# Output projection of a cross-attention from split fp32r operands, with the normalisation ahead of the split of x

**Trace summary.** One profiled execution on the slowest core, in us unless ns is written; L12 is line 12 of the kernel. 1 busy time (PEld: TensorE's weight loads), 2 busy tenths in 40 slices (PEclk: granted clock), 3 DMA queues, 4 the chain that ended last, 5 costly groups with the idle time before them and its releaser, 6 DMA issues.

```text
span 1918.6 us, 37631 instructions
## 1 busy us (share of the span) xinstructions
PE 1742.0 (91%) x13506; PEld 1408.8 (73%) x13507; DVE 982.5 (51%) x2157; ACT 856.0 (45%) x1485; POOL 1059.2 (55%) x787
## 2 busy tenths in 40 slices
PE   6999999999999999999999972999999999999990
PEld 5677667667777667767766751988999899898880
DVE  3555566566566566566656673234323342433425
ACT  3444445445555454444544450345344453544420
POOL 2354555554555465455455462567565585766764
PEclk9999999999999999999999985999999999999995
DMA  5221222223123123123122033345344364544545
GB/s 201 80 62 38 91 80 70 69 69 95 44 69 99 39 69 103 36 77 95 58 81 69 14 115 130 127 156 194 134 157 143 125 205 167 186 159 147 194 119 180
DMA packets 103422, 208.37 MB, mean 109 GB/s; under 512 B 11344, under 2 KB 62224, under 8 KB 102652
## 3 DMA queue, kind: packets, MB, share of 16 engines
q1 hardware_dynamic: 90364, 173.96, 28.1%
q0 software_dynamic: 10880, 28.34, 4.8%
q10 hardware_dynamic: 2048, 4.33, 0.7%
HBM read 149.03 MB, written 57.54 MB: 108 GB/s over the span
## 4 chain that ended last, share of the span: by engine, by line
PE 78%; DVE 9%; issue 6%; ACT 5%; DMA 2%; POOL 1%; DVEq 0%; POOLq 0%; ACTq 0%; SPq 0%
PE ph L1368 17%; PE py L1381 6%; PE py L1380 6%; PE py L1382 6%; PE pa L372 5%; PE psc L474 5%; PE pa L374 4%; PE pa L373 4%; PE pa L364 4%; PE pt L509 4%; PE po L489 3%; PE pa L365 3%; PE pa L366 3%; PE pt L422 2%; ACT prob L682 2%
## 5 line engine op out<-in xcount | busy, mean ns | idle before, releaser
L1530 POOL TENSOR_TENSOR wl<-wraw,wh 128x1024 fp32r<-128x1024 f32 x172 | 409.0, 2398 | 172.7 <-ACT wh L1410 168.2
L1465 DVE CAST hh<-ph 128x384 fp32r<-128x384 f32 x176 | 98.2, 558 | 406.5 <-ACT ph L1425 406.5
L1081 POOL TENSOR_TENSOR acc<-prob 122x800 f32<-122x800 f32 x64 | 121.8, 1902 | 305.9 <-ACT prob L682 304.5
L682 ACT ACTIVATE prob<-prob,mkey 122x400 f32<-122x400 f32 x384 | 217.2, 619 | 113.8 <-DVE prob L810 113.8
L1368 PE MATMUL ph<-xh,wh 128*128 128x384 f32 (+1 forms) x704 | 224.4, 319 | 10.9 <-issue 10.9
L1425 ACT ACTIVATE ph<-ph,b 128x384 f32<-128x384 f32 x176 | 97.6, 554 | 301.8 <-PE ph L1368 301.6
L810 DVE TENSOR_TENSOR prob<-psc,shift 122x400 f32<-122x400 f32 x256 | 134.9, 569 | 178.2 <-PE psc L474 177.8
L1368 PE MATMUL ph<-xh,wl 128*128 128x384 f32 (+1 forms) x704 | 224.1, 318 | 0.0
L1368 PE MATMUL ph<-xl,wh 128*128 128x384 f32 (+1 forms) x704 | 223.5, 317 | 0.0
L364 PE MATMUL pa<-ch,wkh 128*128 128x366 f32 x512 | 193.0, 377 | 32.6 <-DVE kl L820 19.1
L1380 PE MATMUL py<-wh,hh 128*128 128x512 f32 x464 | 183.4, 395 | 2.6 <-DVE hl L1467 2.6
(11 more groups left out here) (183 smaller groups left out, 3959.7 us busy)
## 6 DMA issues: line engine op xcount, KB each, us to landing
wraw<-in_W SPq DMA_DIRECT2D x176, 512.0 KB, 4.4
expert_slots<-zero SPq DMA_DIRECT2D x32, 1024.0 KB, 9.7
craw<-in_ctx SPq DMA_DIRECT2D x16, 732.0 KB, 5.5
craw<-in_ctx SPq DMA_DIRECT2D x16, 712.0 KB, 5.4
xr<-expert_slots SPq DMA_DIRECT2D x10, 768.0 KB
expert_slots<-y POOLq DMA_DIRECT2D x7, 768.0 KB, 4.0
xn<-in_x SPq DMA_DIRECT2D x16, 200.0 KB
x<-in_x SPq DMA_DIRECT2D x16, 200.0 KB
```

What stands on the lines that cost most here:

```text
L682: act.activation(prob[0:KT, t, :], prob[0:KT, t, :], ACT.Exp, bias=mkey[:, bass.ds(NT * b + t, 1)], scale=SCALE).then_inc(p_ready, 1)
L1530: pool.tensor_tensor(wl[j % RING][:, :, :], wraw[(j // 2) % RAW][:, :, j % 2, :], f32(wh[j % RING][:, :, :]), ALU.subtract).then_inc(e_lo, 1)
```

**Starting point.**

| what | value |
|---|---|
| time, median of 3 runs (lowest to highest) | 1923.46 us (1921.63 to 1925.79) |
| the profiled execution: time, span in the trace | 1920.14 us, 1918.6 us |
| TensorE busy (share of the span) | 1742.0 us (91%) |
| VectorE busy | 982.5 us (51%) |
| ScalarE busy | 856.0 us (45%) |
| GpSimd busy | 1059.2 us (55%) |
| chain of work that ended last, by engine | PE 78%, DVE 9%, issue 6%, ACT 5%, DMA 2%, POOL 1% |
| the output projection's line in that chain (L509) | 4% |
| store of zeros to the slots, 1024 KB each: median from issue to landing | 9.7 us |
| load of half a batch's context, 732 KB: median from issue to landing | 5.5 us |

**Reference program.**

```python
def attention(xn, ctx):
    Q, K, V = xn @ W_q.T + b_q, ctx @ W_k.T + b_k, ctx @ W_v.T + b_v      # in 16 heads of 32
    attn = softmax(Q @ K.T / sqrt(32))
    return (attn @ V) @ W_o.T + b_o            # the output projection: 100x512 by 512x512 per batch
x = x + tanh(g_xattn) * attention(layernorm(x), ctx)
x = x + tanh(g_ffn) * experts(layernorm(x))    # top 2 of 8, weights by softmax of the chosen logits
```

**Change tried.** The output projection takes its two operands in halves: `wo` becomes `woh` and `wol`, and the normalised heads `ot` become `oth` and `otl`, all fp32r. Each of its 4 float32 products becomes 3 fp32r products, 12 in all, the form that the query projection has. `normalise` has two more VectorE instructions: the normalised heads are computed once rounded to fp32r, once in float32, and the difference is the low half. In group 0 the normalisation now comes before `x_lo`. `wo` is loaded through the staging area `prob` as the fourth weight, so its load waits until the third weight has been split; ScalarE splits off its high half after the fourth key unit of the second half of batch 0, VectorE its low half after `q_split`. The tile `ones` shrinks from 128 to 100 columns, and the scratch space for software-made DMA descriptors is set to 8192 bytes.

```diff
--- before.py
+++ after.py
@@ -154,7 +154,7 @@
         craw = sb("craw", [P, DC, HALF])
         ch = [sb(f"ch{i}", [P, DC, HALF], F32R) for i in range(2)]
         cl = [sb(f"cl{i}", [P, DC, HALF], F32R) for i in range(2)]
-        wo = sb("wo", [P, DC, D])
+        woh, wol = sb("woh", [P, DC, D], F32R), sb("wol", [P, DC, D], F32R)
 
         kh = [sb(f"kh{i}", [P, NG, SP_], F32R) for i in range(2)]
         kl = [sb(f"kl{i}", [P, NG, SP_], F32R) for i in range(2)]
@@ -174,7 +174,8 @@
         xn = sb("xn", [LQ, D])
         xth, xtl = sb("xth", [P, DC, LQ], F32R), sb("xtl", [P, DC, LQ], F32R)
         rden = sb("rden", [P, LQ])
-        ot = sb("ot", [P, NG, LQ])
+        oth, otl = sb("oth", [P, NG, LQ], F32R), sb("otl", [P, NG, LQ], F32R)
+        of = sb("of", [P, LQ])
         x1 = sb("x1", [LQ, D])
         xn2 = sb("xn2", [LQ, D])
 
@@ -188,7 +189,7 @@
         blockm = sb("blockm", [P, RH])
         rankv = sb("rankv", [LQ, E])
         rowbase = sb("rowbase", [LQ, E])
-        ones = sb("ones", [P, P])
+        ones = sb("ones", [P, LQ])
         onesr = sb("onesr", [LQ, P], F32R)
         gbo = sb("gbo", [LQ, D])
         bq, bk, bv = sb("bq", [P, NG]), sb("bk", [P, NG]), sb("bv", [P, NG])
@@ -251,7 +252,7 @@
         pos_step, idx_ready = sem("pos_step"), sem("idx_ready")
 
         NCONST = 14
-        N_LN1, N_LN2, N_POW, N_GATE, N_POS, N_NORM, N_QT, N_SUM = 2, 2, 4, 7, 9, 2, 1 + NG, 3
+        N_LN1, N_LN2, N_POW, N_GATE, N_POS, N_NORM, N_QT, N_SUM = 2, 2, 4, 7, 9, 4, 1 + NG, 3
 
         def sync(sp):
             flat = prob[:, :, :].rearrange("p t n -> p (t n)")
@@ -321,7 +322,7 @@
             load_w(1, "wv")
             load_w(2, "wq")
             load_ctx(0, 1)
-            sp.dma_start(wo[:, :, :], A["wo"]).then_inc(w_in[3], 16)
+            load_w(3, "wo")
             load_res(0)
             sp.wait_ge(setup_pool, 2)
             clear_slots(0)
@@ -501,13 +502,19 @@
                                      tile_position=(0, h * DK))
                 last.then_inc(pv_done, 1)
 
+            def split_out_product():
+                n = 0
+                for c in range(DC):
+                    for o, w in ((oth, woh), (oth, wol), (otl, woh)):
+                        last = pe.matmul(pt[0:LQ, 0:D], o[:, c, :], w[:, c, :], start=(n == 0), stop=(n == 3 * DC - 1))
+                        n += 1
+                last.then_inc(t_ready, 1)
+
             def out_product(b, kind, prev):
 
                 wait(pe, norm_step, N_NORM * NG * (prev + 1))
                 t_use(b, kind, "op")
-                for c in range(DC):
-                    last = pe.matmul(pt[0:LQ, 0:D], ot[:, c, :], wo[:, c, :], start=(c == 0), stop=(c == DC - 1))
-                last.then_inc(t_ready, 1)
+                split_out_product()
 
             def gate_transposes(b, kind, prev):
                 wait(pe, ln2_done, prev + 1)
@@ -533,11 +540,9 @@
             def bias_product(b, kind):
 
                 pe.wait_ge(setup_dve, 5)
-                pe.wait_ge(w_in[3], 16)
+                pe.wait_ge(w_lo, 4)
                 t_use(b, kind, "op")
-                for c in range(DC):
-                    last = pe.matmul(pt[0:LQ, 0:D], ot[:, c, :], wo[:, c, :], start=(c == 0), stop=(c == DC - 1))
-                last.then_inc(t_ready, 1)
+                split_out_product()
 
             def iteration(b, kind, par):
                 more, prev = kind != "last", kind != "first"
@@ -773,6 +778,7 @@
             split_ctx(1, 0)
             for k in range(UK):
                 unit(0, 1, k, 0)
+            split_weight(3, woh)
             ln1_apply(1)
             for h in range(GH):
                 if h < HT:
@@ -832,7 +838,9 @@
                 dve.wait_ge(pv_done, G + 1)
                 s = Chain(dve, norm_step, N_NORM * G)
                 s.link(dve.reciprocal(rden[:, :], po[:, P:P + LQ]))
-                s.then(dve.tensor_tensor(ot[:, c, :], po[:, 0:LQ], rden[:, :], ALU.mult))
+                s.then(dve.tensor_tensor(oth[:, c, :], po[:, 0:LQ], rden[:, :], ALU.mult))
+                s.link(dve.tensor_tensor(of[:, :], po[:, 0:LQ], rden[:, :], ALU.mult))
+                s.then(dve.tensor_tensor(otl[:, c, :], of[:, :], f32(oth[:, c, :]), ALU.subtract))
 
             def output_bias():
 
@@ -944,10 +952,10 @@
 
                     shifted(G, (0, 1))
                     shifted(G, (2,))
+                    if g or prev:
+                        normalise(G - 1, (g - 1) % NG)
                     if g == 0 and more:
                         x_lo(b, kind, b + 1)
-                    if g or prev:
-                        normalise(G - 1, (g - 1) % NG)
                     if g == 2 and prev:
                         chosen = choices(b, kind, b - 1)
                     next_max(0)
@@ -989,12 +997,15 @@
             dve.memset(seen[:, :], 0.0)
             dve.memset(A["table"][:, :], 0)
             dve.wait_ge(setup_dve, 1)
-            dve.tensor_copy(onesr[:, :], ones[0:LQ, :]).then_inc(setup_dve, 1)
+            dve.tensor_copy(onesr[:, :], ones[0:LQ, 0:1].broadcast_to([LQ, P])).then_inc(setup_dve, 1)
             split_weight(1, wvh, wvl)
             dve.wait_ge(const_in, 16 * NCONST)
             dve.tensor_scalar(mkey[:, :], mkey8[:, :], MASKED, None, ALU.mult).then_inc(setup_dve, 1)
             dve.wait_ge(setup_act, 1)
-            dve.tensor_copy(ot[:, :, :], bv[:, :].unsqueeze(2).broadcast_to([P, NG, LQ])).then_inc(setup_dve, 2)
+            dve.tensor_copy(oth[:, :, :], bv[:, :].unsqueeze(2).broadcast_to([P, NG, LQ])).then_inc(setup_dve, 1)
+            dve.wait_ge(setup_dve, 4)
+            dve.tensor_tensor(otl[:, :, :], bv[:, :].unsqueeze(2).broadcast_to([P, NG, LQ]), f32(oth[:, :, :]),
+                              ALU.subtract).then_inc(setup_dve, 1)
             ln1_stats(0)
             for k in range(UK):
                 key_lo(0, 0, k, 0)
@@ -1003,6 +1014,7 @@
             for k in range(UK):
                 key_lo(0, 1, k, 0)
             q_split(0, "pro", 0)
+            split_weight(3, woh, wol)
             ln1_stats(1)
             dve.wait_ge(m_used, 1)
             for h in range(GH):
@@ -1694,7 +1706,7 @@
         "rowbase": np.broadcast_to(np.arange(E, dtype=np.float32)[None, :] * ROWS, (LQ, E)),
 "units": unit_constants(np),
     }
-    nc = bacc.Bacc("TRN2", target_bir_lowering=False, num_devices=1)
+    nc = bacc.Bacc("TRN2", target_bir_lowering=False, num_devices=1, dynamic_dma_scratch_size=8192)
     feeds, aps = {}, {}
     for name, a in arrays.items():
         a = np.ascontiguousarray(a)
```

**Predicted.** TensorE was taken to set the pace in the attention. Wait -24, products -10, additional VectorE work +4 and start +10 summed to -20 us, giving 1904 us, between 1892 and 1920.

**After the run.** Change in run time: +1.3%.

The changed kernel takes 1949.52 us (median of 4 runs, 1943.1 to 1950.37), the kernel before 1923.38 us: the ratio is 1.0131, with a 95% interval of 1.0112 to 1.015. It is 26 us slower, where 19 us faster was forecast.

What follows compares the result with a forecast made beforehand.

Steps and rivals of the forecast that it cites:

- The twelve products of the output projection take 3.0 us in place of 3.68: Output projection on TensorE: twelve fp32r products priced from the query projection, 0.6 us less, times 16: 10 us gained.
- The wait of 1.87 us before the output projection shrinks by 1.6 us: Group 0: normalisation fits into VectorE's idle time before x_lo; 1.6 us back, times 15 batches: 24 us gained.
- The additional VectorE work in the other groups costs 4 us, mostly where it waits: Three other groups: 0.5 us more VectorE work each, mostly where it waits for TensorE; 4 us lost in all.
- The start costs 10 us: Start, paid once: context load behind two stores of zeros, some 8 us standstill, plus 2 us for the additional split.
- The 2 us for the additional split of wo: Start: the additional split delays the rest by 2 us, on top of the some 8 us standstill.
- The strongest way to the other side: Idle time returns in groups 2 and 3, start costs 14 us, last gathers wait: 1934 us; slower had chance 0.11.

Runs made afterwards that it cites:

- the order alone: The kernel before, with only the normalisation moved ahead of the split of x (x_lo) in group 0, float32 output projection kept: 1901.65 us.

**Why the prediction was wrong.**

The main cause of the slower kernel, 1949.5 for 1923.4 us, is half a microsecond of VectorE work in the wrong place. `normalise`, which divides the heads by their sums, has two more instructions. They move what follows by 0.46 us, and in the third of a batch's four groups of heads (group 2) they push a tiny addition of two SBUF tiles, `slot + rowbase`, into GpSimd's addition of the probabilities. There it takes 1.50 us instead of 0.17, since it ends only with GpSimd's. VectorE's maxima and the low half of the keys of the next batch come later, and TensorE waits 1.88 us for the keys where it waited 0.53. With only that instruction replaced by one that reads PSUM, the changed kernel took 1914.4 us, 35.1 us less. With only the two instructions added to a kernel without the split product, the time rose from 1901.7 to 1948.5 us. The Trainium skill (GPSIMD Engine Reference, "1. Specifications") states that GpSimd's SBUF interfaces are shared with VectorE, with contention for VectorE instructions that run in a 2-port mode or have two SBUF inputs; on the second the trace agrees: 1.50 us with two SBUF inputs, 0.17 us with one at the same moment. GpSimd itself lost nothing, 1.89 us for 1.92.

The second cause is the start. The load of wo was moved behind the third weight's split, and with it, as they follow it in SyncE's queue, the two 1 MB stores of zeros, just ahead of a context load. That load took 13.7 us from issue to landing instead of 4.7. With the zeros put back ahead, and wo staged and split as in the change, the kernel took 1932.3 us, 17.2 us less. The Trainium skill (DMA: Bandwidth & Descriptors, "Queues, rings and completion order") states that each DMA engine consumes the descriptors of one ring in their order; these two durations agree with that. With both repaired the kernel took 1906.3 us.

Step by step:

- "The twelve products of the output projection take 3.0 us in place of 3.68": right, 2.99.
- "The wait of 1.87 us before the output projection shrinks by 1.6 us": half right. It shrank by 0.9 us. I read from the row that the wait ended with the normalised heads and took that for its only cause. But the product writes the PSUM bank from which x_lo, the split of the next batch's x, reads, so behind the first cause stood a second one 1.0 us earlier. The code shows it (the bank's users take turns), and a row names only the last to come. With the order alone changed, TensorE waited 0.97 us, for x_lo, and the kernel took 1901.7 us.
- "The additional VectorE work in the other groups costs 4 us, mostly where it waits": this is the step that failed. I priced the work by its own duration against VectorE's idle time, and did not look at what the shift of 0.5 us would bring together. In group 2 TensorE waited 1.35 us more per batch. Over the 14 full iterations a forecast gain of about 30 us became a loss of 3.1 us, and the last iteration lost 9.6 us. With `slot + rowbase` alone replaced, the 14 iterations took 23.7 us less and the last one 3.6 us less. The other 6.0 us of the last iteration were not tried by themselves: other VectorE instructions with two SBUF inputs met GpSimd's additions and subtractions there, two of them took 1.95 and 2.37 us, each 0.21 us before, though part of what others had lost before came back.
- "The start costs 10 us": the mechanism was right, the size not, 16.6 us. The load came 9.5 us later, and behind that wait TensorE's granted clock was 0.63 (57.87 to 66.00) where the same products had run at 1.00. The 2 us for the additional split of wo are not settled: with the zeros ahead again and the same split, the first full iteration began 5.0 us later than in the kernel before in one execution and 1.0 us later in another, and from 70 to 80 us the granted clock was 0.68 in the first and 1.00 in the second.
- The strongest way to the other side that I named was idle time that returns behind VectorE's longer lists in groups 2 and 3, a start of 14 us and last gathers that wait for descriptor space. It had the place right, and the size of the start nearly, and deserved far more than the 0.11 I gave to slower. Its mechanism is not what happened: with a list as long and one instruction replaced, the wait in group 2 fell from 1.88 to 0.35 us, and the experts, with the last gathers, took 763.08 us for 763.29 before.

The total of 1906.3 us with both causes repaired lies near the forecast 1904, but not by its terms: the order alone gave 21.7 us of it, and the split product on top gave nothing: the kernel stands 4.7 us behind the order alone (1906.3 for 1901.7). The products are 0.65 us shorter per batch, but an undisturbed iteration only 0.2 us (67.7 for 67.95); one iteration took 70.97 us, since the new subtraction in `normalise` took 2.27 us instead of 0.26 beside GpSimd; and the last iteration took 97.9 us for 93.2.

**What to carry to other kernels.**

When instructions are added to an engine that mostly waits, do not price them by their duration alone: look at which later instruction they move into another engine's work, above all a VectorE instruction with two SBUF inputs next to a long GpSimd one. Before a wait is counted as a gain, ask what else the waiting instruction needs (here a PSUM bank), since a row names only the last releaser. When one load in a queue is made to wait, everything issued behind it moves too, so large stores that nobody waits for belong well ahead of the loads that are waited for (16 us in the kernel before) or behind them.

**What was not expected of the hardware.**

Short waits of TensorE can cost twice. In the kernel before, 5 of 13 iterations (from one query projection to the next) took 70.6 us instead of 68.9. The output projection took 5.37 instead of 3.68 us in them. The windows around three successive output projections (start and end, length, busy times of TensorE, its weight loads, VectorE, ScalarE and GpSimd, granted clock, DMA share, GB/s):

```profile
417.00:424.00 7.00, 6.36 (x16) 2.85 (x16) 2.74 (x7) 0.76 (x2) 3.45 (x3) 0.76 0.01 2
487.50:494.50 7.00, 6.26 (x25) 3.70 (x26) 3.73 (x10) 1.10 (x3) 3.56 (x3) 1.00 0.00 0
556.50:563.50 7.00, 6.40 (x25) 3.83 (x26) 3.71 (x10) 1.22 (x3) 3.42 (x3) 1.00 0.00 0
```

In the first the granted clock is 0.76 on average, so partly at 1.2 and partly at 2.4 GHz, in the others at 2.4 GHz throughout, and all of them follow a wait of about 1.9 us. With only the order changed, so that this wait was 0.97 us, no iteration of the 13 was long. With two VectorE instructions added to that, so that TensorE waited 1.88 us in group 2, 10 of 13 were, and the stretch behind that wait ran at 0.79 in one batch and at 1.00 in another:

```profile
464.00:472.00 8.00, 8.00 (x79) 6.70 (x80) 5.26 (x18) 2.76 (x6) 2.09 (x2) 0.79 0.01 2
535.00:543.00 8.00, 7.98 (x105) 6.74 (x106) 6.30 (x20) 3.74 (x7) 2.94 (x2) 1.00 0.01 2
```

A wait of 1.9 us that recurs in every batch thus cost up to 1.7 us more in some of them; what decides in which was not tried. Nor was it tried whether the smaller scratch space for descriptors costs anything by itself: the experts' part of the span is 763.08 us with it and 763.29 without.

Two SBUF inputs are not the only way into such a collision. In the kernel before, one already happened in 15 of 16 batches, to an instruction that compares one SBUF tile with one value per partition: 0.23 us undisturbed, 1.64 us when it began 0.29 us into an addition of GpSimd, and it ended with that addition:

```profile
543.22 1.91 POOL L1082 TENSOR_TENSOR acc<-acc,prob 122x800 f32<-122x800 f32 x1
...
543.51 1.64 DVE L917 TENSOR_SCALAR gone<-rankv,cum 100x8 f32<-100x8 f32 x1
```

In the last batch a conversion of 2 elements per partition took 1.67 us instead of 0.17 in the same way, while a sum over 64 elements that began 0.18 us into another such addition took its usual 0.22 us.
